# A merged quantise-and-feed stage with one round per hand-over and PSUM dealt out anew

### What is the reference?

```python
xn = layernorm(x)
x + ssm_block(xn) + ffn(xn)

def fp4_quant_dequant(x):                 # blocks of 16 along the last dim
    xb = x.reshape(..., n // 16, 16)
    scale = max(max(abs(xb)) / 6, 1e-12)
    xn = xb / scale
    idx = searchsorted(_MID, abs(xn))
    return _GRID[idx] * sign(xn) * scale  # grid 0 .5 1 1.5 2 3 4 6

def ffn(x):                               # H, I = 1024, 2816
    h = silu(fp4_linear(x, w_gate)) * fp4_linear(x, w_up)
    return fp4_linear(h, w_down)          # fp4_linear quantises both inputs
```

### What does the change do?

The pipeline gets two more rounds (NC + 8 for NC + 6). Reciprocal, division and magnitude move one round behind the maximum, scale and so on; multiplication, transposes and eviction move one round later; down comes two rounds later; the order of work in each engine's round is new. PSUM holds one magnitude buffer (two banks) where there were two, and two banks each for gate and up where there was one. The tokens' remainder (xn + x) was computed beside the normalisation, stored to DRAM and loaded back; now x is loaded into the accumulator and ScalarE forms the remainder in place (`rest`). X chains start earlier, own tiles' sums are closed in two or three groups, X and W chains are spread evenly over the H units, there are four token buffers for three, three `xq` for four and three `hqT` for two, and the loads and stores are issued in other rounds to match. The diff, cut to its core:

```diff
-        lead, first_at = (4, (17, 20, 23)) if NPRE else (6, (27, 29, 31))
-        chains = w0 + w1[:lead]
-        for tt, r in enumerate(first_at):
-            chains.insert(r, ("X", tt))
-        w1, PER = w1[lead:], NO - 5
+        LEAD = 5
+        chains = list(w0)
+        for tt in range(LEAD):
+            chains.insert((12 if NPRE else 13) + 3 * tt, ("X", tt))
         spread_over = lambda w, t, n: w[t * len(w) // n:(t + 1) * len(w) // n] if t < n else []
         for tt in range(NO):
-            chains += spread_over(w1, tt, PER) + spread_over([("X", t) for t in range(3, NO)], tt, PER - 1)
             chains.append(("H", tt))
+            chains += ([("X", tt + LEAD)] if tt + LEAD < NO else []) + spread_over(w1, tt, NO)
         for tt in range(NO):
             chains.append(("H", NO + tt))
-            chains += spread_over(w2, tt, PER)
+            chains += spread_over(w2, tt, NO)
...
+        ROUNDS = NC + 8
         place = {c[1]: i for i, c in enumerate(chains) if c[0] == "X"}
         at = {c[1]: i for i, c in enumerate(chains) if c[0] == "H"}
+        seg0_at = {u: at[u] - 3 for u in range(NU)}
         seg1_at = {u: at[u] - 2 for u in range(NU)}
-        seg0_at = {u: at[u] - (2 if u > 0 and at[u] - at[u - 1] == 1 else 3) for u in range(NU)}
-        half0_at = {u: at[u] + 3 for u in range(NU)}
-        half1_at = {u: at[u] + 4 for u in range(NU)}
+        half0_at = {u: at[u] + 5 for u in range(NU)}
+        half1_at = {u: at[u] + 6 for u in range(NU)}
...
-        ps_g = ps("f_psg", [128, CH])
-        ps_u = ps("f_psu", [128, CH])
+        wl, wb = [x[:] for x in xl], [x[:] for x in xrs] + [zb, xqs]
+        ps_g = [ps(f"f_psg{j}", [128, CH]) for j in range(2)]
+        ps_u = [ps(f"f_psu{j}", [128, CH]) for j in range(2)]
         ps_d = ps("f_psd", [128, CH])
         ps_t = ps("w_pst", [128, 8, 128], BF16)
-        big = [ps(f"w_big{j}", [128, D]) for j in range(2)]
+        big = ps("w_big", [128, D])
...
-                def store_rest(sp, tt):
-                    sp.wait_ge(n_r.sem, tt + 1)
-                    sp.dma_start(out=racc[tt * 128:(tt + 1) * 128, :], in_=rb[:]).then_inc(st_r.up(16), 16)
...
-                    if u < NO:
-                        sp.wait_ge(st_r.sem, 16 * (tt + 1))
-                    else:
+                    if u >= NO:
                         sp.wait_ge(f_st[(u - NO) % 5].sem, 16 * ((u - NO) // 5 + 1))
-                    sp.dma_start(out=rt[u % 5][:], in_=racc[tt * 128:(tt + 1) * 128, :]).then_inc(
+                    sp.dma_start(out=rt[u % 5][:], in_=(x_own if u < NO else racc)[tt * 128:(tt + 1) * 128, :]).then_inc(
...
-                block_scale(pool, 0)
-                for r in range(NC + 2):
-                    if r < NC:
-                        pool.tensor_tensor(x3(r), x3(r), spread(r, 1), ALU.mult)._wait_ge(
-                            w_rc.sem, r + 1).then_inc(w_dv.up())
-                    if r + 1 < NC:
-                        block_scale(pool, r + 1)
-                    c = r - 2
+                for r in range(NC + 3):
+                    c = r - 3
                     if c >= 0:
                         if c >= 3:
                             pool.wait_ge(w_tr.sem, chain_turn(c - 3) + 1)
                         pool.tensor_tensor(wq[c % 3][:, :width(c)].rearrange("p (m k) -> p m k", k=16),
                                            x3(c), spread(c, 0), ALU.mult)._wait_ge(
                                                w_rd.sem, 2 * (c + 1)).then_inc(w_ml.up())
+                    if r < NC:
+                        block_scale(pool, r)
+                    c = r - 1
+                    if 0 <= c < NC:
+                        pool.tensor_tensor(x3(c), x3(c), spread(c, 1), ALU.mult)._wait_ge(
+                            w_rc.sem, c + 1).then_inc(w_dv.up())
...
-                    if h == 0:
+                    if h == 0 and u < NO:
+                        v.wait_ge(n_r.sem, u + 1)
+                    elif h == 0:
...
-                    for u in unit_at(seg0_at, r - 1):
-                        if seg1_at[u] > r - 1:
-                            product(v, u, 0)
-                    for u in unit_at(seg1_at, r - 1):
-                        product(v, u, 1)
-                    for u in unit_at(half1_at, r - 1):
-                        if u + 1 == NU or half0_at[u + 1] > r - 1:
-                            add_down(v, u, 1)
                     for u in unit_at(half0_at, r - 1):
                         add_down(v, u, 0)
+                    c = r - 1
+                    if 0 <= c < NC:
+                        v.reciprocal(scale(c, 1), scale(c, 0))._wait_ge(w_sc.sem, c + 1).then_inc(w_rc.up())
                     c = r - 2
                     if 0 <= c < NC:
                         half_round(v, c, ALU.add)._wait_ge(w_ab.sem, c + 1).then_inc(w_rd.up())
                         half_round(v, c, ALU.subtract)._wait_ge(w_rd.sem, 2 * c + 1).then_inc(w_rd.up())
-                    for u in unit_at(seg0_at, r):
-                        if seg1_at[u] == r:
-                            product(v, u, 0)
                     for u in unit_at(half1_at, r):
-                        if u + 1 < NU and half0_at[u + 1] == r:
-                            add_down(v, u, 1)
-                    if r < NC:
-                        v.reciprocal(scale(r, 1), scale(r, 0))._wait_ge(w_sc.sem, r + 1).then_inc(
-                            w_rc.up())
+                        add_down(v, u, 1)
+                    for u in unit_at(seg1_at, r - 1):
+                        product(v, u, 1)
+                    for u in unit_at(seg0_at, r - 1):
+                        product(v, u, 0)
...
-                    if k >= 1:
-                        pe.wait_ge(f_h.sem, k)
+                            pe.wait_ge(w_ev.sem, chain_turn(last_gu[p]) + 1)
+                    if k >= 2:
+                        pe.wait_ge(f_h.sem, k - 1)
                     for kd in range(8):
-                        mi = pe.matmul(ps_g[:, :sl], x[:, kd, :], gu[:, 0, kd, s * sl:(s + 1) * sl],
+                        mi = pe.matmul(ps_g[k % 2][:, :sl], x[:, kd, :], gu[:, 0, kd, s * sl:(s + 1) * sl],
                                        start=(kd == 0), stop=(kd == 7))
                     mi.then_inc(f_g.up())
-                    if k >= 1:
-                        pe.wait_ge(f_p.sem, k)
+                    if k >= 2:
+                        pe.wait_ge(f_p.sem, k - 1)
                     for kd in range(8):
-                        mi = pe.matmul(ps_u[:, :sl], x[:, kd, :], gu[:, 1, kd, s * sl:(s + 1) * sl],
+                        mi = pe.matmul(ps_u[k % 2][:, :sl], x[:, kd, :], gu[:, 1, kd, s * sl:(s + 1) * sl],
...
                 for r in range(ROUNDS):
+                    if 0 <= r - 4 < NC:
+                        turn_chain(pe, r - 4)
+                    for u in unit_at(half1_at, r):
+                        down(pe, u, 1)
+                    for u in unit_at(seg1_at, r):
+                        gate_up(pe, u, 1)
                     if r - 1 in z_of:
                         turn_tokens(pe, z_of[r - 1])
                     for u in unit_at(seg0_at, r):
                         gate_up(pe, u, 0)
-                    if 0 <= r - 3 < NC:
-                        turn_chain(pe, r - 3)
-                    for u in unit_at(half1_at, r):
-                        down(pe, u, 1)
-                    for u in unit_at(seg1_at, r):
-                        gate_up(pe, u, 1)
                     for u in unit_at(half0_at, r):
...
-                        if tt > 0:
-                            act.wait_ge(st_r.sem, 16 * tt)
-                        act.activation(out=rb[:], in_=x, func=AF.Identity, scale=S1, bias=B1).then_inc(n_r.up())
...
+                def rest(act, u):
+                    r, B1, S1 = rt[u % 5], S[:, 10, u:u + 1], S[:, 0, u:u + 1]
+                    act.activation(out=r[:], in_=r[:], func=AF.Identity, scale=S1, bias=B1)._wait_ge(
+                        f_r[u % 5].sem, 16 * (u // 5 + 1)).then_inc(n_r.up())
...
+                    if 0 <= r - 4 < NC:
+                        evict(act, r - 4)
+                    for u in unit_at(seg1_at, r - 1):
+                        silu(act, u, 1)
+                    for u in unit_at(seg0_at, r - 1):
+                        silu(act, u, 0)
+                    c = r - 1
+                    if 0 <= c < NC:
+                        if c >= 1:
+                            act.wait_ge(w_rd.sem, 2 * c)
+                        act.activation(out=big[:, :width(c)], in_=xs[c % NB][:, :width(c)],
+                                       func=AF.Abs, scale=BIG)._wait_ge(w_dv.sem, c + 1).then_inc(w_ab.up())
                     if r - 1 in z_of:
                         turned(act, z_of[r - 1])
-                    for u in unit_at(seg0_at, r):
-                        silu(act, u, 0)
-                    if 0 <= r - 3 < NC:
-                        evict(act, r - 3)
```

(105 more changed lines are left out.)

8 lines of the change are left out of this document (3 added, 5 removed).

### What did one profiled run look like?

The page is one execution under the profiler, slowest core; times in us unless marked ns, Lnnn a source line. Parts: engine busy times, 40 slices in busy tenths (PEclk is TensorE's granted clock), DMA queues, the critical chain, the costliest instruction groups (busy, mean ns, idle before and its releaser), DMA issues. The chain is left out here.

```text
span 3127.3 us, 63927 instructions; the slowest of 8 cores (3109.2 to 3127.3 us)
## 1 busy us (share of the span) xinstructions
PE 2059.1 (66%) x23374; PEld 1321.5 (42%) x23374; DVE 2511.7 (80%) x2463; ACT 2285.5 (73%) x2983; POOL 1909.0 (61%) x1613
## 2 busy tenths in 40 slices
PE   1234577589699865666666667663667767677776
PEld 1122233345244434555555556563333444344443
DVE  7765456766488866899899899895999999899884
ACT  6865554666455557989988988985888888778883
POOL 6765445754246763553453453321999999988984
PEclk9976688889899976667667766765998998888888
DMA  7745556876633365010000001006211101422222
GB/s 222 229 152 170 169 162 200 254 222 210 214 141 142 132 185 127 25 47 20 19 23 33 19 19 37 19 2 142 72 34 38 26 26 36 80 72 89 67 84 89
DMA packets 176985, 316.53 MB, mean 101 GB/s; under 512 B 34768, under 2 KB 98720, under 8 KB 174752
## 3 DMA queue, kind: packets, MB, share of 16 engines
q1 hardware_dynamic: 176672, 312.35, 32.4%
HBM read 215.97 MB, written 96.34 MB: 100 GB/s over the span
## 5 line engine op out<-in xcount | busy, mean ns | idle before, releaser
L1785 DVE TENSOR_TENSOR_SCAN s_hb<-s_ab,h_sb,s_psu 128x896 f32<-128x896 f32 (+1 forms) x512 | 821.2, 1663 | 85.7 <-PE s_psu L1564 71.1
L1319 DVE SCALAR_TENSOR_TENSOR pf_E<-pf_E,pf_psu 128x1344 f32<-128x1344 f32 x512 | 778.2, 1552 | 108.2 <-PE pf_psu L1177 52.6
L1826 POOL TENSOR_TENSOR s_hcb<-s_hb,s_Crep 128x896 bf16<-128x896 f32 (+1 forms) x512 | 766.8, 1540 | 128.1 <-DVE s_hb L1785 120.5
L1254 ACT ACTIVATE pf_E<-pf_D,A_sb 128x1344 f32<-128x1344 f32 x512 | 705.2, 1428 | 76.4 <-DVE pf_E L1319 72.8
L1177 PE MATMUL pf_psu<-pf_Bd,pf_dxT 128*128 128x64 bf16 x10752 | 550.9, 222 | 261.7 <-DVE pf_E L1319 254.4
L1177 PEld LDWEIGHTS pf_psu<-pf_Bd,pf_dxT 128*128 128x128 bf16 x10752 | 494.2, 117 | 336.3 <-issue 333.5
L1747 ACT ACTIVATE s_ab<-s_dt,A_sb 128x896 f32<-128x896 f32 (+1 forms) x512 | 439.4, 871 | 34.6 <-DVE s_hb L1785 32.9
L1564 PE MATMUL s_psu<-s_Bd,s_dxT 128*128 128x64 bf16 x5632 | 276.4, 202 | 180.1 <-DVE s_hb L1785 165.3
L435 POOL TENSOR_TENSOR w_x<-w_x,w_sml 128x1024 f32<-128x1024 f32 (+1 forms) x112 | 208.0, 1858 | 295.4 <-DVE w_sml L530 295.2
L1564 PEld LDWEIGHTS s_psu<-s_Bd,s_dxT 128*128 128x128 bf16 x5632 | 236.7, 104 | 319.6 <-issue 299.6
L1270 POOL TENSOR_SCALAR pf_dt<-pf_dt 128x512 f32<-128x512 f32 x90 | 119.2, 1325 | 408.1 <-ACT pf_dt L1202 406.9
(11 more groups left out here) (152 smaller groups left out, 3565.6 us busy)
## 6 DMA issues: line engine op xcount, KB each, us to landing
w_xl<-x_pre SPq DMA_DIRECT2D x42, 512.0 KB, 4.4
sxc<-c_xc SPq DMA_DIRECT2D x48, 448.0 KB, 2.7
pf_xct<-sxc SPq DMA_DIRECT2D x15, 1344.0 KB, 6.2
f_r<-racc SPq DMA_DIRECT2D x33, 512.0 KB, 5.8
racc<-f_r SPq DMA_DIRECT2D x33, 512.0 KB, 5.8
w_x<-wg SPq DMA_DIRECT2D x22, 512.0 KB, 5.7
w_xl<-x_own SPq DMA_DIRECT2D x22, 512.0 KB, 4.8
w_x<-wu SPq DMA_DIRECT2D x22, 512.0 KB, 4.8
```

The lines of the kernel that those rows point to most:

```text
L1254: act.activation(out=Eb[k % 4][:], in_=Db[et % 2][:, t0:t0 + CW], func=AF.Exp, scale=A_sb[:, col:col + 1])._wait_ge(b_cs.sem, et + 1).then ...
L1319: v.scalar_tensor_tensor(Eb[k % 4][:], Eb[k % 4][:], 1.0, ps_u[k % 2][:, 0:CW], ALU.mult, ALU.mult, accum_out=acc[:, col, c:c + 1])._wait_ ...
L1785: v.tensor_tensor_scan(hb[k % 4][:, 0:width(w)], ab[k % 4][:, 0:width(w)], ps_u[k % 2][:, 0:width(w)], h0_sb[:, col:col + 1], ALU.mult, AL ...
L1826: pool.tensor_tensor(hcb[k % 4][:, 0:wd], hb[k % 4][:, 0:wd], Crep[:, n, 0:wd], ALU.mult)._wait_ge(s_h.sem, k + 1).then_inc(s_hc.up())
```

### How long did it take before?

| | us |
|---|---|
| kernel before, median of 3 runs | 3128.38 (3126.78 to 3197.18) |
| the profiled execution's own time | 3128.82 |
| its span, core 7 (slowest) | 3127.3 |
| its span, core 6 | 3114.1 |
| all odd cores | 3122.1 to 3127.3 |
| all even cores | 3109.2 to 3116.2 |
| busy on core 7: TensorE, VectorE, ScalarE, GpSimd | 2059.1, 2511.7, 2285.5, 1909.0 |

### What was predicted before the run?

Hand-overs inside a round, with no engine filled, bound the merged stage; 127 us less there on core 7, which ends last, gives about 3000 us, with core 6 at about 2970. Forecast 3005 us, range 2930 to 3085.

### Faster or slower?

Faster: a run takes 2.7% less time than it did.

The changed kernel takes 3046.34 us (median of 4 runs, 3042.72 to 3117.83) against 3130.08 us for the kernel before; the ratio is 0.9732, with a 95% interval of 0.9709 to 0.9755, so it is faster by 2.7%.

A forecast was written before the change was run, and what follows sets the result against it.

The forecast's parts named there:

- the merged stage: Stage of 112 rounds to near 821 us on core 7, 152 to 1142 on core 6; claimed filled by no engine.
- hand-overs inside a round: Merged stage, within 500 us: GpSimd's division waits 199 us for VectorE's reciprocal, VectorE's product 127.5 us for up matmuls.
- rounds of their own: Merged stage: reciprocal, division, magnitude and rounding each get separate rounds, taking their waits off the round; no separate size.
- VectorE's share on core 7: Merged stage: share rises from 63% to 75%, so the stage takes 695 us, 127 less: about 3000.
- Core 6: 200 to 700 us falls to 370 at 75% busy, 130 less; some 15 us from between; ends about 2970.
- the tail: Core 6's stretch after 900 us: gives nothing, as TensorE is 99.5% busy at clock 1.00.
- Second banks: Merged stage: two banks each for gate and up let TensorE run a segment ahead; no separate size.
- The store of the rest: Merged stage: one store and its wait go too; no size given.
- The way to slower: Single magnitude buffer adds some 0.6 us to each of 112 rounds, giving 3195 us; 0.06 chance of over 2% slower.

### Why was the prediction right, and where its sizes were off?

**What bounded the stage: right in the main.** The prediction said that no engine filled the merged stage (VectorE 63% of 822 us on core 7) and that hand-overs inside a round did. The trace bears it out: VectorE does the same work after the change, and of the 101 us of idle time that it lost in the stage on core 7, 98 stood in front of its products of silu and up (163 us before, 65 after). So the main cause of the measured gain is that hand-overs which VectorE had stood waiting for now have room: a round more, or a later place in VectorE's queue, so that the wait is over when its turn comes.

Two runs of the changed kernel show that this room is needed, each with one group of VectorE's instructions back at its old place in the round. With the reciprocal at the end of the round the kernel took 3195 us instead of 3043, and GpSimd's wait for it on core 7 went from 85 to 374 us; with the products ahead of the roundings it took 3235 us, and VectorE's wait in front of them went from 65 to 284 us. Both are slower than the kernel before. Both also close a tighter loop than it had: its roundings came two rounds behind the magnitude and its silu a round ahead of the product, which the change gave up. So these runs show what the places are worth in the new pipeline, and not how much of the 85 us of gain they brought.

The prediction said that reciprocal, division, magnitude and rounding get rounds of their own. The code gives less: the first three of a chain still share one round, now one behind its maximum and scale. What gained a round is the way from maximum to reciprocal, from rounding to multiplication, from the gate matmuls to the silu, and from eviction to down. Division and magnitude still follow the reciprocal in the same round, so it has to stand early in VectorE's.

The other parts, each alone in the kernel before, bring little or harm on the odd cores: the new list of chains 13 us less, no store of the rest about 8 us less, the new PSUM some 125 us more. They were not tried together without the new rounds, nor the new rounds with the old PSUM: with one bank each, by the order in the code, TensorE and VectorE would wait for each other for ever where units follow without a chain between. The new order of work on TensorE, ScalarE and GpSimd was not tested by itself either. So the share of the rounds and the order is had by what is left: of the 91 us by which core 7's last product comes earlier, the list alone gave 14, the missing store alone 9, and undoing the second banks' waits cost 24, while the casts cost 9 of their own; if these add up, which no run tests, some 53 are left.

The Trainium skill's page "Perfetto Trace Analysis" says of the engines' execution queues, in its section "Tensor Engine Instruction (MATMUL, LD_WEIGHTS)", that "ACT/DVE/GPSIMD are strict FIFO". The trace agrees: in the run with the products moved forward VectorE stood idle for 284 us in all in front of products whose silu was late, and GpSimd waited 311 us for the reciprocal that stands behind them in VectorE's queue.

**VectorE's share on core 7: mis-sized.** The prediction took 75%, which no row of the kernel before gives, hence a stage of 695 us and 127 us of gain; measured were 518.6 us of work in 718, 72%, and 97 us of core 7's span. That the average came near is in part luck, for the three parts of the stage differ. The first product came 17 us earlier and the first part took 254 instead of 294 us, with VectorE at 72%. The second took 151 instead of 212, with VectorE at 97%: there an engine is filled now. The third became longer, 125 instead of 98 us. Here the prediction's "no engine fills that stage" was wrong from the start: before the change TensorE was busy 98 of these 98 us at clock 1.00, so that nothing could be won, which the prediction saw on core 6 and not on core 7. Nor did it name a loss there. The loss comes from the casts: the change moved 10 of 32 weight tiles' casts of the odd cores into the last part, where ScalarE waits for their loads. With that number alone put back the third part took 101 us, the second 163 instead of 151, and the kernel 3028 us, some 10 to 15 less. The new wait of the down matmuls for VectorE's addition does not explain the third part: of its 51 us in the stage 5 fall there, where the products wait 38 us for the silu (waits of core 7, 571 to 700 us):

```profile
DVE w_x L480 <- ACT f_h L661: 37.9, 7, 12.4
...
PE f_psd L554 <- DVE f_r L489: 4.8, 8, 1.4
```

**Core 6: mis-sized the other way.** The prediction took 75% busy there as well, for the stretch from 200 to 700 us (with 55.5% before for all of it, where the trace has 57.4% on average), and gave some 15 us to what lies between it and the tail: 2970 us. VectorE reached 86.7% from 300 to 400 us and the core ended at 2909 us; the first part took 321 instead of 448 us and the second, most of which the prediction left with 15 us, 225 instead of 299. The tail, said to give nothing because TensorE fills it, took 211 instead of 193 us between its first and last product; why it became longer is open. The even cores gained twice as much as the odd ones, which did not help the kernel's time: the odd cores still ended last, as was said.

**Second banks.** The prediction named the second PSUM banks for gate and up as what lets TensorE run ahead. With TensorE waiting in the first two parts as if there were one bank each, the changed kernel took 3067 us: 24 us of the gain on the slowest core, some 75 on the even ones. VectorE's wait in front of its products on core 7 was 85 us then, beside 163 before and 65 with the second banks.

**The store of the rest.** The prediction mentioned it without a size. Taken out alone from the kernel before it gave about 8 us on the slowest core but 42 on the even cores, where SyncE had waited 167 us in all to issue it (core 6).

**The way to slower** was the one magnitude buffer, at 0.6 us in each of 112 rounds, 67 us in all; the 0.6 us stands on no row. In the old rounds it is worse than that: with the new PSUM alone the kernel took 3270 us and ScalarE waited 228 us for the roundings on core 7. In the new rounds the same wait is 55 us, near the size that was named, and the kernel is faster all the same; what the wait costs there was not measured.

### What carries over to other kernels?

In a software pipeline over queues that keep their order, look for the hand-over whose receiver stands waiting in nearly every round, and give it a round more before adding buffers: the same new PSUM was a loss of 140 us in the old rounds, and its second banks were part of the gain in the new ones. Then look at what stands behind a waiting instruction in its queue, since one instruction at another place in the round was worth more than the whole change here. Size each part of a stage by itself, with the engine that fills it: an average of 63% hid a part in which TensorE was busy all the time. Where cores have different roles, do so for each role: the even cores' 205 us count for no more than the odd cores' 90, which end last.

### What did the runs show of the hardware that was not expected?

TensorE's busy time became shorter although no matmul went away. Over core 7's whole span it fell from 2059.1 to 2030.6 us, with 23374 matmuls and transposes in both traces. In the stage the same 528 matmuls of gate took 138.1 us before and 130.7 after (line, count, busy us, mean ns; before, then after):

```profile
L556 PE MATMUL f_psg<-wall,f_xq 128*128 128x448 bf16 (+1 forms) x528 | 138.1, 412 | 0.0
...
L538 PE MATMUL f_psg<-wall,f_xq 128*128 128x448 bf16 (+1 forms) x528 | 130.7, 396 | 29.4 <-ACT f_h L661 29.4
```

The stage's sums of 461.0 and 426.6 us can't be compared as they stand, since 46 matmuls and transposes fewer lie in the window that ends at 718 us.

On core 6, from 300 to 400 us, the granted clock was 0.76 with TensorE 64% busy before, and 0.90 with it 83% busy after; from 400 to 900 us it was 1.00. In these rows the granted clock rose where the gaps between TensorE's bursts were filled, and less of the work ran at the lower level of 1.2 GHz. The busy share alone does not tell the clock: in the run with waits as if gate and up had one bank each, core 6 had 0.95 at 78% busy from 200 to 300 us, and the changed kernel 0.91 at 83% there.
